# Ordering GpSimd's three instructions of a half turn in a macaron block: product first, pair sum and addition behind it

## The chip, the cores and the metric

The kernel runs on one core of one Trainium2 chip. The metric is device time in microseconds (us). The kernel before takes 1051.3 us, the median of three runs (1050.56 to 1051.88).

## The reference

The input is two sequences of 512 tokens with 512 features. Three layers follow one another, each with a layer norm in front and its result added to x: half a gated feed-forward network (FFN, 1792 inner features, int4 weights with group scales), a selective state-space layer, and the same half FFN again.

```
x = x + 0.5 * ffn(layernorm(x))        # silu(xn Wg) * (xn Wu) @ Wd
x = x + mamba(layernorm(x))
x = x + 0.5 * ffn(layernorm(x))

# mamba: u, gate = split(xn @ W_in); u = silu(conv(u) + b)
# dt, B, C = three RMS norms of u @ Wx; delta = softplus(dt @ Wdt + bias)
state = exp(delta * A) * state + (delta * u) * B      # per token, 1024 channels x 16 states
y     = sum over the 16 states of state * C
out   = ((y + u * D) * silu(gate)) @ W_out
```

The change touches two parts of the scan: the product (delta * u) * B, and the sum of state * C over the states.

## The kernel before

**Tiles and stages.** The 1024 tokens are cut into four chunks of 256 (two to a sequence). Each chunk goes through four stages: ffn layer 1, mamba (projection, convolution, B, C and delta), out (gate and output projection), ffn layer 2. `schedule` (L59) lists the 16 stages in one fixed order, and every engine has a program of its own that walks this list. Nothing is planned at run time: each engine issues its instructions in order, and semaphores tie the engines together.

**The scan in the background.** The scan of a chunk is cut into four passes of four states. A pass has four turns, each for two of the eight groups of 128 channels. A turn has two half turns h = 0 and 1, each for two states: so 8 half turns to a pass, 128 in all. Passes lie inside the stages of other chunks: an ffn stage carries up to two, an out or mamba stage up to one. For a half turn the engines do this:

- ScalarE makes the decays exp(delta * A) (`decay`, L526).
- GpSimd makes the product of delta * u and B for both groups and both states in one instruction of 128 x 1024 elements (`weigh`, L372). It has one buffer for each h, so the product for the next turn must wait until the two scans of the same h in this turn have read it (the semaphore `scan_s`).
- VectorE runs four scan instructions (`scan`, L765, in two pairs), which wait for the product (`w_s`), and multiplies the states by C (`times_c`, L780, twice).
- GpSimd adds the two states of a group (the pair sum, `add_up`, L381, which waits for both `times_c`, the semaphore `z_s`) and adds the result to y (L388, which counts `sum_s`).

**What orders GpSimd.** `turn` (L407) holds, for each h, `add_up` of this turn and then `weigh` of the next turn, or `weigh_next` in the last turn of a pass, which makes the product for the first turn of the pass behind it. `weigh_next` waits for the B rows of that pass and, at the first pass of a chunk, for delta * u (`du_s`). A pass in a mamba or out stage leaves its last half turn (`left`) to `finish`, which runs later: in a mamba stage at its end, behind the two norm instructions (`prepare`, L362 and L365) and the power for the RMS norms (L468); for an out stage in the stage behind it.

**Who waits for the sums.** `times_c` of a half turn waits until the pair of the same h one turn earlier has been added to y (`sum_s`), since both use one buffer. And in an out stage VectorE waits, ahead of its first scan, until all additions to y of that stage's chunk are done:

```
dve.wait_ge(sum_s, 2 * CHUNK_TURNS * (c + 1))   # L1067
```

The normalisation in front of some stages has its two GpSimd instructions (`norm_rstd`, L362 and L365) in the same queue behind all work of the pass before. Those of a stage that is not prepared earlier (mamba of chunks 1 and 3, ffn layer 2 of chunk 2) are waited for by ScalarE at once; those of mamba(2), ffn(1,3) and ffn(2,0) are issued at the end of the stage ahead.

**Other lines.** In a mamba stage VectorE also runs the convolution's taps (L946) and the silu products (L953); in ffn stages it forms h from TensorE's gate and up (L857, L866); L1007 and L1013 make delta and delta * u over 2048 elements; L1026 and L1031 are the gate and the final y in an out stage.

Of the kernel before, what the change touches and what calls it, by code (L numbers as in the profile page):

```python
# [128 lines left out]
def first(*values):  # L129

    return all(isinstance(v, int) and v == 0 for v in values)


def macaron_kernel(nc, x_in, gq, gs, uq, us, dq, ds_, wstream, convw, convb, wx, lnw, wdt, dtb, a_in, dpar, bc_dram, y_out):
    with ExitStack() as ctx:
# [214 lines left out]
        def _(g):  # L350
# [16 lines left out]
            def weigh(c, p, jj, h):  # L367

                G = CHUNK_TURNS * c + TURNS * p + jj
                if not first(G):  # L370
                    g.wait_ge(scan_s, 4 * G + (2 * h - 2))
                nc.gpsimd.tensor_tensor(wbuf[:, 2 * h:2 * h + 2, :, :],  # L372
                                        u2[:, c % 2, bass.ds(2 * jj, 2), :].unsqueeze(2).to_broadcast([P, 2, QN, T]),
                                        bcr[:, p % 2, 0, QN * h:QN * h + QN, :].unsqueeze(1).to_broadcast([P, 2, QN, T]),
                                        ALU.mult).then_inc(w_s[h], 1)

            def add_up(c, p, jj, h):

                G = CHUNK_TURNS * c + TURNS * p + jj
                g.wait_ge(z_s, 4 * G + (2 * h + 2))  # L380
                nc.gpsimd.tensor_tensor(zbuf[:, h, 0, :, :], zbuf[:, h, 0, :, :], zbuf[:, h, 1, :, :], ALU.add).then_inc(zz_s[h], 1)  # L381
                if p == 0 and h == 0:
                    g.wait_ge(yi_s, DT * (c + 1))
                g.wait_ge(zz_s[h], G + 1)
                if h:
                    g.wait_ge(sum_s, 2 * G + 1)
                yj = y2[:, c % 2, bass.ds(2 * jj, 2), :]
                nc.gpsimd.tensor_tensor(yj, yj, zbuf[:, h, 0, :, :], ALU.add).then_inc(sum_s, 1)  # L388

            def pass_start(c, p):  # L390
                g.wait_ge(bc_s[p % 2], 32 * ((PASSES * c + p) // 2 + 1))

            def weigh_next(c, p, h):

                if p + 1 < PASSES:
                    c, p = c, p + 1
                elif c + 1 < NC and h in (0, 1) and (c, p) in CROSSED:
                    c, p = c + 1, 0
                else:
                    return  # L400
                if h == 0:
                    if p == 0:
                        g.wait_ge(du_s, c + 1)
                    pass_start(c, p)
                weigh(c, p, 0, h)

            def turn(c, p, jj, left):  # L407
                if first(c, p, jj):
                    g.wait_ge(du_s, c + 1)
                    pass_start(c, p)  # L410
                    for h in (0, 1):
                        weigh(c, p, jj, h)
                last = isinstance(jj, int) and jj == TURNS - 1
                for h in (0, 1):
                    if last and left and h == 1:
                        return
                    add_up(c, p, jj, h)
                    if last:
                        weigh_next(c, p, h)
                    else:  # L420
                        weigh(c, p, jj + 1, h)

            def run_pass(pas, left=False):

                if pas:
                    turns(lambda jj: turn(pas[0], pas[1], jj, left))

            def finish(pas):
                if pas:
                    add_up(*pas, TURNS - 1, 1)  # L430
                    weigh_next(*pas, 1)

            def rest(stage):
                finish(REST.get(stage))
# [24 lines left out]
            def mamba(c, pas, nxt):  # L459
                if ("m", c) not in PREPARED:  # L460
                    norm_rstd(("m", c))
                rest(("m", c))
                run_pass(pas, True)
                prepare(nxt)
                g.wait_ge(ms_s, 2 * (c + 1))
                if c:
                    g.wait_ge(sn_s, 3 * TT * c)
                nc.gpsimd.tensor_tensor(rms[:], ms[:], neghalf[:, :].rearrange("p (a b) -> p a b", a=3), ALU.pow).then_inc(rms_s, 1)  # L468
                finish(pas)
# [800 lines left out]
```

## Time and profile before

| what | value |
| --- | --- |
| median of three runs | 1051.3 us |
| profiled execution, its own time | 1048.74 us |
| its span, first to last instruction | 1046.6 us |
| mean granted TensorE clock | 0.875 |
| TensorE matmul (PE) busy | 800.1 us, 76% |
| VectorE (DVE) busy | 805.4 us, 77% |
| GpSimd (POOL) busy | 675.3 us, 65% |
| ScalarE (ACT) busy | 431.6 us, 41% |

The shares are averages over 16 stages with different limits. The passes of the scan run from about 161 to 945 us of the span; before and behind them GpSimd has next to nothing to do. Stages are told apart below by their layer and chunk: ffn layer 1 of chunk 1 is ffn(1,1), and so on.

### The profile page before, as it was taken

How to read it: one execution, taken by the hardware profiler on the slowest of the kernel's cores; microseconds unless marked ns; L12 is line 12 of the kernel's file. 1: busy time of each engine (PE TensorE's matmuls, PEld its weight loads, DVE VectorE, ACT ScalarE, POOL GpSimd, SP SyncE). 2: the span in 40 equal slices, each digit the busy share in tenths (PEclk: the TensorE clock that was granted, in tenths of full speed). 3: DMA queues.
4: the chain of work that ended last, by engine and by line, in shares of the span. 5: the costliest groups of instructions: out<-in, count | busy, mean ns of one | idle time of the engine just before them, and what ended most of it. 6: DMA issues, size and time to landing. Idle time of an engine off the chain costs nothing.

```text
span 1046.6 us, 14734 instructions
## 1 busy us (share of the span) xinstructions
PE 800.1 (76%) x4104; PEld 548.6 (52%) x4104; DVE 805.4 (77%) x1554; ACT 431.6 (41%) x1019; POOL 675.3 (65%) x466
## 2 busy tenths in 40 slices
PE   3897799653589876517996869957979757989798
PEld 2665676342456544415654536636646434656465
DVE  5762628979999897999998989948889999993212
ACT  4222644343564443537643444426844433431100
POOL 3210107947599989557999989961789988990000
PEclk9998789776599998856999979987889987999899
DMA  9982310120101033201012320002010430004000
GB/s 319 320 272 80 91 44 0 41 61 20 42 1 40 33 111 109 70 1 42 1 40 93 116 74 29 12 11 83 31 41 0 131 98 33 0 1 140 1 0 20
DMA packets 40854, 69.43 MB, mean 66 GB/s; under 512 B 4032, under 2 KB 18624, under 8 KB 40800
## 3 DMA queue, kind: packets, MB, share of 16 engines
q1 hardware_dynamic: 40800, 68.82, 20.6%
q8 instruction: 20, 0.33, 0.1%
q14 instruction: 34, 0.28, 0.1%
HBM read 66.58 MB, written 2.23 MB: 66 GB/s over the span
## 4 chain that ended last, share of the span: by engine, by line
POOL 36%; PE 16%; DVE 10%; issue 7%; ACT 6%; DVEq 0%; POOLq 0%; ACTq 0%
POOL scanbuf L372 15%; POOL scanbuf L381 10%; POOL y L388 10%; PE gu L1117 4%; DVE st L765 4%; PE acc L1131 3%; PE gu L1219 2%; PE acc L1188 2%; ACT dA L526 2%; PE acc L1225 2%; DVE hT_f L946 2%; PE gu L1090 1%; DVE scanbuf L780 1%; DVE u L953 1%; POOL ln L362 1%
## 5 line engine op out<-in xcount | busy, mean ns | idle before, releaser
L372 POOL TENSOR_TENSOR scanbuf<-u,scanbuf 128x1024 f32<-128x1024 f32 x128 | 302.8, 2366 | 43.2 <-DVE u L1013 43.2
L526 ACT ACTIVATE dA<-delta,a_sb 128x256 f32<-128x256 f32 x512 | 219.9, 472 | 119.4 <-DVE st L765 119.0
L1131 PE MATMUL acc<-wd,hT_f 128*128 (+1 forms) x448 | 224.8, 629 | 44.9 <-DVE hT_f L866 44.8
L381 POOL TENSOR_TENSOR scanbuf<-scanbuf 128x512 f32<-128x512 f32 x128 | 174.3, 1362 | 87.2 <-DVE scanbuf L780 87.1
L1117 PE MATMUL gu<-xT_f,wg 128*128 128x256 f16 x1344 | 180.7, 289 | 17.2 <-POOL wu L456 8.1
L765 DVE TENSOR_TENSOR_SCAN st<-dA,carry,scanbuf 128x256 f32<-128x256 f32 x256 | 177.2, 742 | 20.8 <-POOL scanbuf L372 14.6
L1117 PEld LDWEIGHTS gu<-xT_f,wg 128*128 (+1 forms) x1344 | 138.0, 103 | 97.5 <-issue 72.3
L765 DVE TENSOR_TENSOR_SCAN st<-dA,scanbuf 128x256 f32<-128x256 f32 x256 | 161.7, 681 | 26.9 <-POOL scanbuf L372 18.6
L1117 PE MATMUL gu<-xT_f,wu 128*128 128x256 f16 x1344 | 171.2, 279 | 0.0
L388 POOL TENSOR_TENSOR y<-y,scanbuf 128x512 f32<-128x512 f32 x128 | 162.8, 1272 | 11.1
L780 DVE TENSOR_TENSOR scanbuf<-st,scanbuf 128x512 f32<-128x512 f32 x256 | 168.9, 679 | 1.1
L551 ACT ACTIVATE tbuf<-gu 128x256 f32<-128x256 f32 x112 | 43.1, 384 | 262.5 <-PE gu L1117 252.3
L1117 PEld LDWEIGHTS gu<-xT_f,wu 128*128 (+1 forms) x1344 | 135.1, 101 | 18.9
L1131 PEld LDWEIGHTS acc<-wd,hT_f 128*128 128x128 f32 x448 | 79.2, 195 | 121.5 <-issue 106.9
L857 DVE SCALAR_TENSOR_TENSOR tbuf<-tbuf,gu 128x256 f32<-128x256 f32 x112 | 46.4, 414 | 76.5 <-ACT tbuf L551 76.5
L362 POOL TENSOR_TENSOR ln<-ln,neghalf 128x1 f32<-128x1 f32 x32 | 17.1, 551 | 117.2 <-DVE ln L733 117.2
L1090 PE MATMUL gu<-ident,xn 128*128 128x128 f32 x128 | 27.7, 388 | 80.5 <-ACT xn L490 68.9
L1188 PE MATMUL acc<-xT_f,stream 128*128 128x256 f32 x256 | 68.9, 434 | 22.8 <-ACT hist L617 19.5
L1219 PE MATMUL gu<-xT_f,stream 128*128 128x256 f32 x256 | 64.7, 406 | 24.9 <-DVE y L1031 23.9
L1188 PEld LDWEIGHTS acc<-xT_f,stream 128*128 128x128 f32 x256 | 55.9, 223 | 34.6 <-issue 20.5
L1219 PEld LDWEIGHTS gu<-xT_f,stream 128*128 128x128 f32 x256 | 51.2, 204 | 42.1 <-issue 31.8
L1090 PEld LDWEIGHTS gu<-ident,xn 128*128 128x128 f32 x128 | 22.3, 203 | 90.8 <-issue 75.9
(80 smaller groups left out, 723.1 us busy)
## 6 DMA issues: line engine op xcount, KB each, us to landing
stream<-in_wstream SPq DMA_DIRECT2D x96, 256.0 KB, 2.6
scanbuf<-bc_scratch SPq DMA_DIRECT2D x32, 512.0 KB, 4.7
scanbuf<-in_gate_q SPq DMA_DIRECT2D x6, 512.0 KB, 5.4
scanbuf<-in_gate_s SPq DMA_DIRECT2D x6, 512.0 KB, 6.9
scanbuf<-in_up_q SPq DMA_DIRECT2D x6, 512.0 KB, 6.8
scanbuf<-in_up_s SPq DMA_DIRECT2D x6, 512.0 KB, 8.0
y<-in_down_q SPq DMA_DIRECT2D x12, 256.0 KB, 3.8
y<-in_down_s SPq DMA_DIRECT2D x12, 256.0 KB, 4.4
```

Of the source, the lines that this page charges most:

```text
L372: nc.gpsimd.tensor_tensor(wbuf[:, 2 * h:2 * h + 2, :, :], u2[:, c % 2, bass.ds(2 * jj, 2), :].unsqueeze(2).to_broadcast([P, 2, QN, T]), bc ...
L381: nc.gpsimd.tensor_tensor(zbuf[:, h, 0, :, :], zbuf[:, h, 0, :, :], zbuf[:, h, 1, :, :], ALU.add).then_inc(zz_s[h], 1)
L388: nc.gpsimd.tensor_tensor(yj, yj, zbuf[:, h, 0, :, :], ALU.add).then_inc(sum_s, 1)
L526: ins = nc.scalar.activation(dA[k % 2][:, i, :], tile(delta2[:, c % 2, :, :], j), ACT.Exp, scale=a_sb[:, p, bass.ds(j, 1), a:a + 1].rearra ...
L765: ins = nc.vector.tensor_tensor_scan(st[k % 2][:, i, :], dA[k % 2][:, i, :], wbuf[:, k, i, :], init, ALU.mult, ALU.add)
L780: nc.vector.tensor_tensor(zbuf[:, k // 2, :, k % 2, :], st[k % 2][:, :, :], bcr[:, p % 2, 1, cs:cs + QN, :], ALU.mult).then_inc(z_s, 1)
L857: nc.vector.scalar_tensor_tensor(tbuf[:, s, :], tbuf[:, s, :], 1.0, gu[s][:, 0, :], ALU.add, ALU.mult).then_inc(a_s, 1)
L1090: ins = nc.tensor.transpose(tp[tt][:, k * P:(k + 1) * P], xn[:, tt, k * P:(k + 1) * P], ident[:])
L1117: ins = nc.tensor.matmul(gu[s][:, which, :], w[:, a, k, bass.ds(it * 256 + s * P, P)], xT16[:, b, k, :], start=(k == 0 and a == b), stop=( ...
L1131: ins = nc.tensor.matmul(acc[tt][:, :], hT[:, s, tt * P:(tt + 1) * P], tile(wd, it * 2 + s), start=starts, stop=ends)
L1188: ins = nc.tensor.matmul(wi[j % 2][0], w[:, k * P:(k + 1) * P], xT[:, k, :], start=(k == 0), stop=(k == KH - 1))
L1219: ins = nc.tensor.matmul(gu[j % 2][:, 0, :], w[:, k * P:(k + 1) * P], xT[:, k, :], start=(k == 0), stop=(k == KH - 1))
```

## The change

For each half turn, GpSimd's instructions change places: the product for the same half of the next turn (the half turn two ahead) is issued before the pair sum and the addition to y of the present one. The same is done in `finish`. No instruction is added or removed, no wait is added or removed, and no other engine's program changes.

```
--- before.py
+++ after.py
@@ -414,11 +414,11 @@
                 for h in (0, 1):
                     if last and left and h == 1:
                         return
-                    add_up(c, p, jj, h)
                     if last:
                         weigh_next(c, p, h)
                     else:
                         weigh(c, p, jj + 1, h)
+                    add_up(c, p, jj, h)
 
             def run_pass(pas, left=False):
 
@@ -427,8 +427,8 @@
 
             def finish(pas):
                 if pas:
+                    weigh_next(*pas, 1)
                     add_up(*pas, TURNS - 1, 1)
-                    weigh_next(*pas, 1)
 
             def rest(stage):
                 finish(REST.get(stage))
```

## Rows read from the trace of the kernel before

**Rows 1.** Costliest groups, GpSimd: busy us, mean ns, idle us before

```profile
L372 POOL TENSOR_TENSOR scanbuf<-u,scanbuf 128x1024 f32<-128x1024 f32 x128 | 302.8, 2366 | 43.2 <-DVE u L1013 43.2
L381 POOL TENSOR_TENSOR scanbuf<-scanbuf 128x512 f32<-128x512 f32 x128 | 174.3, 1362 | 87.2 <-DVE scanbuf L780 87.1
L388 POOL TENSOR_TENSOR y<-y,scanbuf 128x512 f32<-128x512 f32 x128 | 162.8, 1272 | 11.1
```

**Rows 2.** Who waited for whom: total us, times, longest us

```profile
DVE st L765 <- POOL scanbuf L372: 33.2, 75, 2.0
```

**Rows 3.** Timeline, one half turn in ffn(1,2): start us, us, [idle before <-releaser]

```profile
339.23 1.26 POOL L381 TENSOR_TENSOR scanbuf<-scanbuf 128x512 f32<-128x512 f32 x1
...
344.11 1.26 POOL L381 TENSOR_TENSOR scanbuf<-scanbuf 128x512 f32<-128x512 f32 x1
...
344.18 1.28 DVE L765 TENSOR_TENSOR_SCAN st<-dA,scanbuf 128x256 f32<-128x256 f32 x2 [0.47 <-POOL scanbuf L372]
```

**Rows 4.** Timeline, first half turn and end of the pass in ffn(1,1)

```profile
165.41 1.27 DVE L765 TENSOR_TENSOR_SCAN st<-dA,scanbuf 128x256 f32<-128x256 f32 x2
...
167.99 1.27 POOL L381 TENSOR_TENSOR scanbuf<-scanbuf 128x512 f32<-128x512 f32 x1 [1.82 <-DVE scanbuf L780]
...
207.54 1.06 POOL L362 TENSOR_TENSOR ln<-ln,neghalf 128x1 f32<-128x1 f32 x2 [0.16 <-DVE ln L733]
```

**Rows 5.** Timeline, mamba(2): a turn of its middle, and its end

```profile
449.55 1.39 DVE L765 TENSOR_TENSOR_SCAN st<-dA,carry,scanbuf 128x256 f32<-128x256 f32 x2
...
451.75 1.26 POOL L381 TENSOR_TENSOR scanbuf<-scanbuf 128x512 f32<-128x512 f32 x1 [5.86 <-DVE scanbuf L780]
...
455.35 3.00 DVE L953 SCALAR_TENSOR_TENSOR u<-u,tbuf 128x256 f32<-128x256 f32 x2
...
459.44 2.52 POOL L372 TENSOR_TENSOR scanbuf<-u,scanbuf 128x1024 f32<-128x1024 f32 x1
...
466.92 0.73 DVE L953 SCALAR_TENSOR_TENSOR u<-u,hT_f 128x256 f32<-128x256 f32 x2
...
473.20 1.12 POOL L362 TENSOR_TENSOR ln<-ln,neghalf 128x1 f32<-128x1 f32 x2
```

**Rows 6.** L946 in mamba(2), mamba(3): stretch, us, DVE busy, clock, DMA, GB/s

```profile
404.00:481.00 77.00, 19.33 (x24) 0.65 0.14 44
691.00:736.00 45.00, 10.21 (x24) 0.72 0.23 71
```

**Rows 7.** Timeline, start of ffn(1,2), start and end of out(0)

```profile
286.16 1.27 POOL L381 TENSOR_TENSOR scanbuf<-scanbuf 128x512 f32<-128x512 f32 x1 [0.20 <-DVE scanbuf L780]
...
366.56 2.68 DVE L765 TENSOR_TENSOR_SCAN st<-dA,carry,scanbuf 128x256 f32<-128x256 f32 x4 [2.43 <-POOL y L388]
...
379.67 1.39 DVE L765 TENSOR_TENSOR_SCAN st<-dA,carry,scanbuf 128x256 f32<-128x256 f32 x2
...
406.75 1.07 POOL L362 TENSOR_TENSOR ln<-ln,neghalf 128x1 f32<-128x1 f32 x2
```

**Rows 8.** Timeline, start of ffn(1,3)

```profile
613.70 2.44 DVE L765 TENSOR_TENSOR_SCAN st<-dA,scanbuf 128x256 f32<-128x256 f32 x4 [0.34 <-ACT dA L526]
...
617.47 1.26 POOL L381 TENSOR_TENSOR scanbuf<-scanbuf 128x512 f32<-128x512 f32 x1 [1.73 <-DVE scanbuf L780]
```

**Rows 9.** Timeline, ffn(2,1) where the scan passes from chunk 2 to chunk 3

```profile
769.59 1.28 DVE L765 TENSOR_TENSOR_SCAN st<-dA,scanbuf 128x256 f32<-128x256 f32 x2 [0.48 <-POOL scanbuf L372]
...
775.96 2.34 POOL L372 TENSOR_TENSOR scanbuf<-u,scanbuf 128x1024 f32<-128x1024 f32 x1 [3.81 <-DVE u L1013]
```

**Rows 10.** Timeline, start of ffn(2,2), its last pair sum, first gate of out(3)

```profile
866.70 2.67 DVE L765 TENSOR_TENSOR_SCAN st<-dA,carry,scanbuf 128x256 f32<-128x256 f32 x4
...
870.62 1.26 POOL L381 TENSOR_TENSOR scanbuf<-scanbuf 128x512 f32<-128x512 f32 x1 [2.46 <-DVE scanbuf L780]
...
943.42 1.27 POOL L381 TENSOR_TENSOR scanbuf<-scanbuf 128x512 f32<-128x512 f32 x1 [1.74 <-DVE scanbuf L780]
...
946.06 0.43 DVE L1026 SCALAR_TENSOR_TENSOR gu<-tbuf,gu 128x256 f32<-128x256 f32 x1 [1.53 <-POOL y L388]
```

More of the change, by code:

```diff
@@ L416, in turn @@
                         return
-                    add_up(c, p, jj, h)
                     if last:
@@ L421, in turn @@
                         weigh(c, p, jj + 1, h)
+                    add_up(c, p, jj, h)
             def run_pass(pas, left=False):
@@ L429, in finish @@
                 if pas:
+                    weigh_next(*pas, 1)
                     add_up(*pas, TURNS - 1, 1)
-                    weigh_next(*pas, 1)
             def rest(stage):
```

## The prediction

> **What bounds the kernel now.** I read the page first, then the table of who waited for whom, then the timelines of GpSimd and VectorE side by side, stage by stage. The costliest groups give GpSimd's half turn: a product of 2.37 us, a pair sum of 1.27 (1.36 with the cases in which it was held up) and an addition of 1.27, so 4.9 us [rows 1]. The product group has idle time in front of it only for delta * u; the pair sum has 87.2 us, all for VectorE's `times_c` [rows 1]. VectorE's scans waited 33.2 us for the product in 75 places [rows 2].
>
> The timeline of an ffn stage shows how both fit together. From one pair sum to the next GpSimd takes 4.88 us without idle time (339.23 to 344.11), and VectorE waits 0.47 us for the product in the same half turn [rows 3]. So VectorE needs 4.4 us where GpSimd needs 4.9, and GpSimd sets the pace of every ffn stage that carries scans. A change of order leaves the 4.9 us as they are. What it can move is when such an unbroken stretch begins, how far VectorE runs ahead inside it, and what hangs on its last instruction. I therefore went through the places where a stretch begins or ends.
>
> **The change part by part.** No instruction is added. The product is now released by the second scan of its half, the pair sum needs the `times_c` behind it. In an unbroken stretch each product comes one sum and addition (2.5 us) earlier against VectorE, and each addition one product (2.37 us) later. The first is worth only VectorE's waits; the second costs only where somebody waits for an addition.
>
> *ffn(1,1).* The stretch begins with the pair sum at 167.99; the scans that release the product end at 165.41 + 1.27 = 166.68, so with 0.1 us for the semaphore (an estimate) GpSimd starts at 166.8, 1.2 us earlier. It runs unbroken to the norm of mamba(1), which is on the path and starts at 207.54 with 0.16 us of idle time [rows 4]. VectorE, with its waits of 0.47 gone, has that norm's operands earlier still. Gain 1.3 us. Bounds: nothing, and VectorE's waits here, six of 0.47 [rows 3], 2.8.
>
> *mamba(1) and mamba(2).* Here VectorE is the bound, and GpSimd can only be in its way. Two silu products take 0.73 us at 466.92, and 3.00 us at 455.35, where GpSimd is inside an unbroken string of sum, addition and product, twice, from 451.75 to 459.44 + 2.52 = 461.96 [rows 5]. The 24 taps take 19.33 us in mamba(2) and 10.21 us in mamba(3), which carries no scan [rows 6]. So each of these VectorE instructions stands behind one GpSimd instruction. Behind the change the string has the same six members and begins with the scans' end, 449.55 + 1.39 = 450.94, plus 0.1, instead of 451.75: 0.7 us earlier [rows 5]. VectorE's two silus and two taps still wait for four members of it and come out 0.7 us earlier. This holds for two turns of a stage: 1.4 us. In the turn ahead of them the string is broken in two; there the silus meet the product instead of the pair sum. The product starts some 1.4 us (two `times_c`, about twice the 0.81 us from 450.94 to 451.75, less the overlap) ahead of them and lasts 2.37, so the first silu waits about 1.0 us, against a wait of the same size that a later tap loses in part: loss 0.4. At the end, product and sum can start behind the silus at 466.92 + 0.73 and take 4.9 us, to 472.5, where the norm on the path started at 473.20: gain 0.7 [rows 5]. Together 1.7 us a stage, 3.4 for two. Bounds: the contention falls by half, (19.33 - 10.21) / 2 = 4.6 a stage gained [rows 6]; or every one of three silu groups a stage stands behind a whole product, 7.1 lost.
>
> The Trainium skill (SBUF — State Buffer, section on who interferes with whom) says that GpSimd and a VectorE instruction with two SBUF inputs take a shared pair of ports as an exclusive lock, and that whichever starts first holds it for its whole instruction. The 3.00 us against 0.73 [rows 5] agree with it. It speaks against this change: the longest GpSimd instruction now starts first. What that would cost is the first rival.
>
> *out(0) and out(1).* VectorE waits at L1067 for all additions of the chunk ahead of its first scan: 2.43 us at 366.56 [rows 7]. The last addition now stands behind one more product: +2.37. GpSimd's stretch, which began at 286.16 with 0.20 idle, starts about 0.9 earlier (the 0.20 and the 0.7 of the mamba stage's end). So the first scan moves to 368.0, 1.45 later, and all that ffn(1,2) gained for VectorE is waited away here. Inside out(0) the second turn's scans end at 379.67 + 1.39 + 1.45 = 382.5; from there GpSimd has five products and five sums, 24.5 us, to 407.1, where the norm on the path started at 406.75 [rows 7]. Loss 0.3, and the same in out(1): 0.6. Bounds: a gain of 0.9 (the late start hidden), and a loss of 2.37, each.
>
> *ffn(1,3).* The stretch starts with the scans' end, 613.70 + 2.44 + 0.1 = 616.2, not 617.47 [rows 8], and ends in the norm of mamba(3), again on the path. Gain 1.2. Bounds 0 and 3.9 (that and the 2.5 of lead).
>
> *ffn(2,1) and out(2).* At the crossing from chunk 2 to 3 the product waits for delta * u, and GpSimd sits idle 3.81 us in front of 775.96 [rows 9]. The pair sum and addition that filled part of this gap now queue behind that wait; the lead is lost there. Ahead of it VectorE loses four waits of at most 0.48 [rows 9], 1.5 us together, and delta * u comes that much earlier. In out(2) `times_c` comes about 1.8 us behind the start of its scans (1.39 [rows 7] and one short gate product), while the addition it needs ends 2.5 us behind the product: 0.6 given back. Gain 0.9. Bounds: a loss of 2.5 (sum and addition in full) and a gain of 1.5.
>
> *ffn(2,2) and out(3).* The stretch starts at 866.70 + 2.67 + 0.1 = 869.5, not 870.62: 1.1. The 1.74 us in front of the last pair sum go too, as its scans come 2.5 us earlier; no product follows here. The first gate of out(3) waits 1.53 us for exactly that last addition [rows 10], and TensorE runs on from it to the end. Gain 2.8. Bounds 1.1 and 3.6 (1.1 and 2.5).
>
> The sum: -1.3 - 3.4 + 0.6 - 1.2 - 0.9 - 2.8 = -9.0 us. Against the profiled execution's own 1048.74 (a span of 1046.6 and 2.1 around it) that is 1039.7. The median of the runs is 2.6 us above that execution, so I put the forecast at 1051.3 - 9.0 = 1042.3 us; its own range is 1038 to 1046.5.
>
> **The rivals.** *The product gets in VectorE's way (slower).* Place: the three silu groups of mamba(1) and mamba(2). Price: a whole product, 2.37, in front of each of six groups, 14.2 us in place of the 3.4 gained: -9.0 + 3.4 + 14.2 = +8.6, so 1059.9 us. It decides from 0.93 us a group on (the other gains of 5.6 over six). For it: 3.00 us against 0.73 [rows 5]. Against it: in the two later turns the silus come 4.4 us behind the scans that release the product, which is over by then.
>
> *Only GpSimd's pace counts (no change).* The stretches stay as long, the late start of both out stages (1.45 each) is kept to their end, the mamba stages give nothing, and only the earlier starts remain: -1.3 - 1.2 - 0.9 - 1.1 + 2.9 = -1.6, so 1049.7. For it: 4.88 us without a gap [rows 3]. Against it: out(0) has slack for GpSimd to catch up.
>
> *Less contention (faster still).* The mamba stages lose half of the taps' 9.1 us: -9.0 + 3.4 - 9.2 = -14.8, so 1036.5. For it: mamba(3) [rows 6]. Against it: the number of GpSimd instructions beside the taps stays the same.
>
> **How the numbers follow.** Forecast 0.50, product in the way 0.11, only pace 0.14, less contention 0.12, and 0.13 for a gain between 2 and 5 us, with some terms lost. A measurement of this kernel can tell about 0.2%, 2.1 us, from no change. So faster 0.75, same 0.14, slower 0.11. The range 1035 to 1050.5 leaves out the slower case and the ends of the others, about 0.2.
>
> **What would show it.** In the changed trace the scans' wait for the product falls from 33.2 us to under 15, and what remains lies in ffn(1,2), ffn(2,0), ffn(1,3) and ffn(2,2). GpSimd's idle time moves from the pair sum to the product, whose releaser is then the scan. The first scan of out(0) waits 6 us or more for L388, where it was 2.43. mamba(1) and mamba(2) are each 1 to 2 us shorter, and from the first gate of out(3) to the end nothing changes. The prediction is wrong if the taps of mamba(2) rise above 19.33 us or its silu groups above 3.00, or if out(0) ends more than 2 us later against its ffn stage's begin.

## The result, and the profile after

The kernel after takes 1048.25 us (median of eight runs, 1047.31 to 1051.08), the kernel before on the same chip 1051.12 (1050.56 to 1051.88). The ratio is 0.9977, 95% interval 0.9966 to 0.9988: a gain of 2.9 us by the medians and 2.4 by the ratio (0.0023 x 1051), where the forecast was 9.0. The profiled execution of after took 1050.07 us (span 1047.9, granted clock 0.859), 1.8 above its median; that of before was 2.4 below its own. So the two traces differ by +1.3 us where the medians differ by -2.9, and only differences inside the stages can be read from them.

The page's costliest groups of after, GpSimd alone (busy us, mean ns, then idle time before them), answer to [rows 1]:

```profile
L372 POOL TENSOR_TENSOR scanbuf<-u,scanbuf 128x1024 f32<-128x1024 f32 x128 | 307.0, 2399 | 128.5 <-DVE st L765 80.1
L381 POOL TENSOR_TENSOR scanbuf<-scanbuf 128x512 f32<-128x512 f32 x128 | 169.8, 1327 | 1.0 <-DVE scanbuf L780 1.0
L388 POOL TENSOR_TENSOR y<-y,scanbuf 128x512 f32<-128x512 f32 x128 | 162.8, 1272 | 11.1
```

The idle time has moved from the pair sum (87.2 before) to the product, and what ends it is the scan. That is the change at work. The table of who waited for whom, VectorE's scans (total us, times, longest), answers to [rows 2]:

```profile
DVE st L765 <- POOL scanbuf L372: 12.7, 24, 2.0
DVE st L765 <- issue: 12.7, 7, 5.9
...
DVE st L765 <- POOL y L388: 5.7, 1, 5.7
```

The scans' waits for the product fell from 33.2 to 12.7 us, 20.5 less. Beside them stand two long ones, 5.7 and 5.9 us: the wait at L1067 at the head of out(0) and of out(1). The second has no releaser by name, but it is the same instruction at the same place (571.02, below).

Where the time went, stage by stage, from the start of one norm's first GpSimd instruction (L362) to that of another, in both profiled executions:

| stretch | L362 at its end, before / after | forecast | after less before |
| --- | --- | --- | --- |
| ffn(1,1) | 207.54 / 207.74 | -1.3 | -1.6 |
| mamba(1) | 272.10 / 271.79 | -1.7 | -0.5 |
| ffn(1,2), out(0) | 406.75 / 406.92 | +0.3 | +0.5 |
| mamba(2) | 473.20 / 472.24 | -1.7 | -1.1 |
| ffn(2,0), out(1) | 607.79 / 609.93 | +0.3 | +3.1 |
| ffn(1,3) | 695.67 / 696.56 | -1.2 | -1.3 |
| mamba(3) | 724.09 / 725.30 | 0 | +0.3 |
| ffn(2,1), out(2) | 857.60 / 862.58 | -0.9 | +3.8 |
| ffn(2,2), out(3) | 974.63 / 975.75 | -2.8 | -3.9 |

(The first starts at 90.40 and 92.23 and has mamba(0) in it; what lies ahead is not touched by the change and differed by 1.8 us. So places in two traces are compared below by their distance from the L362 at the start of their stretch.) Such differences scatter: e9 below, with the order of before, has 1.2 us more in mamba(1). Two rows stand out of that: ffn(2,0) with out(1), and ffn(2,1) with out(2), 2.8 and 4.7 us worse than forecast.

**The delta line meets the product.** Both stretches hold a chunk's L1007 and L1013 (2048 elements each, both inputs in SBUF). The timeline of ffn(2,0) around L1007, before (start us, duration, engine and line, [idle before <- releaser]):

```profile
504.82 2.37 POOL L372 TENSOR_TENSOR scanbuf<-u,scanbuf 128x1024 f32<-128x1024 f32 x1
...
506.43 2.90 DVE L1007 TENSOR_TENSOR delta<-delta,y 128x2048 f32<-128x2048 f32 x1
...
511.44 2.79 PE L1131 MATMUL acc<-wd,hT_f 128*128 x4 [2.12 <-DVE hT_f L866]
```

and after:

```profile
504.97 2.36 POOL L372 TENSOR_TENSOR scanbuf<-u,scanbuf 128x1024 f32<-128x1024 f32 x1
505.27 4.21 DVE L1007 TENSOR_TENSOR delta<-delta,y 128x2048 f32<-128x2048 f32 x1
507.29 3.32 POOL L381 TENSOR_TENSOR scanbuf<-scanbuf 128x512 f32<-128x512 f32 x1
...
511.59 3.78 PE L1131 MATMUL acc<-wd,hT_f 128*128 x4 [3.98 <-DVE hT_f L866]
```

Counted from the L362 of this stretch (473.20 and 472.24), VectorE comes to L1007 after 33.03 us, before after 33.23: 0.20 sooner. But it now comes 0.30 us behind the start of a product, not 1.61, and stands until that product ends (504.97 + 2.36 = 507.33). It is another product than in before: the one for the first half of turn 3, which the scan just ahead of L1007 now releases, and which in before came only at 511.76, behind pair sum and addition. So L1007 ends 1.1 us later in its stretch than before, and what lead there was is gone. In ffn(2,1) it is the same, 4.29 us for 3.01:

```profile
757.64 2.36 POOL L372 TENSOR_TENSOR scanbuf<-u,scanbuf 128x1024 f32<-128x1024 f32 x1
...
757.86 4.29 DVE L1007 TENSOR_TENSOR delta<-delta,y 128x2048 f32<-128x2048 f32 x1
```

In ffn(1,2) VectorE was 0.07 us the earlier one, and the product stood instead:

```profile
304.40 2.28 DVE L1007 TENSOR_TENSOR delta<-delta,y 128x2048 f32<-128x2048 f32 x1
...
304.47 4.42 POOL L372 TENSOR_TENSOR scanbuf<-u,scanbuf 128x1024 f32<-128x1024 f32 x1
```

The Trainium skill (SBUF — State Buffer, section on who interferes with whom) has the rule: a VectorE instruction with two SBUF inputs contends with a GpSimd instruction that reads SBUF, and the pair of ports that they share is an exclusive lock. These three cases agree with it, from both sides. The scans and `times_c`, which have one input in PSUM, show no such delay: a `times_c` at 337.75 in before took its usual 0.68 us inside a product that ran from 336.91 to 339.27.

TensorE meanwhile waits 3.98 us for h, before 2.12. Stretches of the trace (us, PE busy and count, granted clock, DMA share, GB/s), before and then after:

```profile
509.40:511.40 2.00, 0.00 (x0) 1.00 0.00 0
511.50:514.00 2.50, 2.50 (x4) 0.69 0.00 0
```

```profile
507.60:511.50 3.90, 0.02 (x1) 0.88 0.00 0
511.60:515.10 3.50, 3.50 (x4) 0.50 0.00 0
515.20:517.30 2.10, 2.10 (x12) 0.50 0.02 4
```

Behind the longer gap the matmuls ran at half the clock, the lower of its two levels, and took 3.78 us instead of 2.79. So VectorE has its next gate late: it comes to L1013 after 52.20 us of the stretch, before after 49.95. In ffn(1,2), where L1007 came first, it comes 1.1 us sooner than before (48.45 and 49.57).

**The head of an out stage.** Around the start of out(0) and of out(1) after:

```profile
366.05 1.26 POOL L388 TENSOR_TENSOR y<-y,scanbuf 128x512 f32<-128x512 f32 x1
...
367.60 2.68 DVE L765 TENSOR_TENSOR_SCAN st<-dA,carry,scanbuf 128x256 f32<-128x256 f32 x4 [5.71 <-POOL y L388]
...
370.37 2.35 POOL L372 TENSOR_TENSOR scanbuf<-u,scanbuf 128x1024 f32<-128x1024 f32 x1 [3.05 <-DVE st L765]
...
571.02 2.44 DVE L765 TENSOR_TENSOR_SCAN st<-dA,scanbuf 128x256 f32<-128x256 f32 x4 [5.86 <-issue]
...
573.54 2.35 POOL L372 TENSOR_TENSOR scanbuf<-u,scanbuf 128x1024 f32<-128x1024 f32 x1 [3.06 <-DVE st L765]
```

VectorE waits for GpSimd's last addition, 5.71 us where it was 2.43 [rows 7] (the prediction had put it at 6 or more), and then GpSimd, which sets the pace, waits 3.05 us for VectorE's first scans. Each stands for the other in turn, and whatever lead VectorE had won in the ffn stage ends here.

### The profile page after: what moved, and what is told of

It reads as the page before. It is cut to its first block, busy times and chain, and to the rows that moved or that the text cites. A ratio compares the mean times of both kernels' runs of the same rounds, so it can differ in the third digit from the quotient of the medians.

```text
span 1047.9 us, 14734 instructions
## 1 busy us (share of the span) xinstructions
PE 807.5 (77%) x4104; PEld 558.3 (53%) x4104; DVE 799.3 (76%) x1554; ACT 430.2 (41%) x1019; POOL 672.7 (64%) x466
## 4 chain that ended last, share of the span: by engine, by line
POOL 27%; PE 18%; DVE 13%; issue 12%; ACT 6%; DVEq 0%; POOLq 0%; ACTq 0%
POOL scanbuf L372 10%; POOL scanbuf L381 8%; POOL y L388 8%; DVE st L765 5%; PE gu L1117 5%; PE acc L1131 4%; PE gu L1219 3%; PE acc L1188 2%; ACT dA L526 2%; PE gu L1090 2%; DVE u L953 2%; DVE hT_f L946 1%; PE acc L1225 1%; DVE scanbuf L780 1%; POOL ln L362 1%
## 5 line engine op out<-in xcount | busy, mean ns | idle before, releaser
L372 POOL TENSOR_TENSOR scanbuf<-u,scanbuf 128x1024 f32<-128x1024 f32 x128 | 307.0, 2399 | 128.5 <-DVE st L765 80.1
L1117 PE MATMUL gu<-xT_f,wu 128*128 128x256 f16 x1344 | 174.7, 282 | 0.0
L381 POOL TENSOR_TENSOR scanbuf<-scanbuf 128x512 f32<-128x512 f32 x128 | 169.8, 1327 | 1.0 <-DVE scanbuf L780 1.0
L1117 PEld LDWEIGHTS gu<-xT_f,wu 128*128 (+1 forms) x1344 | 136.6, 102 | 20.5
L1090 PE MATMUL gu<-ident,xn 128*128 128x128 f32 x128 | 29.9, 411 | 82.8 <-ACT xn L490 72.2
L362 POOL TENSOR_TENSOR ln<-ln,neghalf 128x1 f32<-128x1 f32 x32 | 17.1, 551 | 118.0 <-DVE ln L733 118.0
L1219 PE MATMUL gu<-xT_f,stream 128*128 128x256 f32 x256 | 68.1, 424 | 27.2 <-DVE y L1031 26.8
L1219 PEld LDWEIGHTS gu<-xT_f,stream 128*128 128x128 f32 x256 | 54.2, 215 | 44.2 <-issue 34.9
L1090 PEld LDWEIGHTS gu<-ident,xn 128*128 128x128 f32 x128 | 24.0, 215 | 92.3 <-issue 78.4
```

The source lines that it names most:

```text
L372: nc.gpsimd.tensor_tensor(wbuf[:, 2 * h:2 * h + 2, :, :], u2[:, c % 2, bass.ds(2 * jj, 2), :].unsqueeze(2).to_broadcast([P, 2, QN, T]), bc ...
L1090: ins = nc.tensor.transpose(tp[tt][:, k * P:(k + 1) * P], xn[:, tt, k * P:(k + 1) * P], ident[:])
L1117: ins = nc.tensor.matmul(gu[s][:, which, :], w[:, a, k, bass.ds(it * 256 + s * P, P)], xT16[:, b, k, :], start=(k == 0 and a == b), stop=( ...
L1219: ins = nc.tensor.matmul(gu[j % 2][:, 0, :], w[:, k * P:(k + 1) * P], xT[:, k, :], start=(k == 0), stop=(k == KH - 1))
```

## The experiments

Theory A: the delta lines held by a product cost the time. Theory B: the last addition of a chunk, one product later, costs it through the wait at L1067 and in the crossing of ffn(2,1). Each run stands beside the kernel before on the same chip, 1050.5 to 1050.8 us; after itself was measured beside 1051.1, so a difference of medians between two kernels also holds some tenths of a us between their chips. What the stretches gained or lost against before, in the profiled executions:

| kernel | median us | ffn(1,2), out(0) | ffn(2,0), out(1) | ffn(2,1), out(2) |
| --- | --- | --- | --- | --- |
| after | 1048.3 | +0.5 | +3.1 | +3.8 |
| e1 products held | 1045.0 | +0.4 | +1.2 | +0.3 |
| e3 last turn sums first | 1042.5 | -2.2 | +0.6 | +0.3 |
| e4 both | 1035.6 | -1.4 | -1.3 | -2.0 |
| e5 wait moved | 1034.2 | -4.8 | -2.9 | +2.4 |
| e10 wait moved, products held | 1032.9 | -4.6 | -4.1 | +0.3 |
| e9 before, wait moved | 1048.6 | -1.1 | -1.0 | 0.0 |

**e1: products held until the delta lines are through.** The edit to after, in the first pass of ffn(1,2), ffn(2,0) and ffn(2,1):

```
+                    if tail is not None and (jj, h) == (2, 0):
+                        g.wait_ge(delta_s, tail + 1)
+                    if tail is not None and (jj, h) == (3, 1):
+                        g.wait_ge(du_s, tail + 1)
```

> The changed kernel, in which GpSimd waits for delta before the product that follows the first half of turn 2, and for delta * u before the last product of the pass, in the pass beside which VectorE makes delta (L1007) and delta * u (L1013). Theory A (the lead that the change gives VectorE is lost where L1007 and L1013 meet a product already running and wait for its end; in ffn(2,0) and ffn(2,1) L1007 took 4.21 and 4.29 us instead of 2.90 and 3.01): L1007 and L1013 fall to about 2.3 us each, TensorE's gap behind L1007 shrinks, and the time is about 1043 us (1041 to 1045), 4 to 6 below the changed kernel's 1048.25. Theory B (the lead is lost only at the wait of an out stage for all additions, L1067): the ffn stages end earlier, the out stages start when they did, and the time stays within 1.5 us of 1048.25.

Measured 1045.0 us (1043.2 to 1045.6), ratio 0.9943 (0.9930 to 0.9956). Its timeline in ffn(2,0):

```profile
502.60 2.28 DVE L1007 TENSOR_TENSOR delta<-delta,y 128x2048 f32<-128x2048 f32 x1
...
504.97 2.36 POOL L372 TENSOR_TENSOR scanbuf<-u,scanbuf 128x1024 f32<-128x1024 f32 x1 [2.61 <-DVE delta L1007]
```

GpSimd now idles 2.61 us, and the kernel is 3.2 us faster than after. All L1007 take 2.28 us; L1013 still takes up to 3.16. The stretch with out(1) comes back by 1.9 us, that with out(2) by 3.5. Theory A holds for 3.2 us, at the slow end of what it had put; at the head of out(1) VectorE now waits 7.42 us (5.86 in after), so part of the lead that the hold saves is waited away there.

**e2: the old order in those three passes alone** (`early=(layer, c) not in TAIL`, with sums first where it is false).

> The changed kernel with the order of before (sums first) in the three passes beside which VectorE makes delta, the first passes of ffn(1,2), ffn(2,0) and ffn(2,1); everywhere else the product first. Theory A: L1007 goes back to some 2.9 to 3.0 us in all three, TensorE's clock does not fall there; ffn(1,2), where the changed kernel's L1007 took 2.28, loses its luck: about 1046.5 us (1045 to 1048). Theory B: a little worse than the changed kernel, 1048.5 to 1050, as three passes lose their lead.

Measured 1044.7 us, ratio 0.9932 (0.9919 to 0.9946): 3.6 faster than after. The delta lines are back at what they took before (2.89 in ffn(2,0), 3.00 in ffn(2,1)). Theory A put this at 1046.5, B at 1048.5 or more, so A came nearer, though the time lies below what either had put. But the pass of ffn(2,1) is the last of chunk 2, and the old order there takes away a part of B's cause too: that stretch gains most (4.4 us against after), and e2 alone does not part the two.

**e3: sums first in the last turn of a chunk's last pass alone.**

```
+                    if last and p == PASSES - 1:
+                        add_up(c, p, jj, h)
+                        weigh_next(c, p, h)
+                        continue
```

> The changed kernel with the sums first in the last turn of the last pass of a chunk only, so that the last addition of chunks 0 and 1 no longer stands behind one more product, and at the crossing to chunk 3 the sums fill the wait for delta * u. Theory B: the first scan of out(0) and out(1) starts up to 2.4 us earlier and the crossing gives up to 2.5: about 1043.5 us (1042 to 1046). Theory A: the out stages gain 1 to 2 us each at most, the lock's loss in ffn(2,0) and ffn(2,1) stays: about 1046 us (1045 to 1048).

Measured 1042.5 us, ratio 0.9924 (0.9911 to 0.9936): 5.7 faster than after, with L1007 still at up to 4.29 us. VectorE's waits at the heads of out(0) and out(1) fall from 5.71 and 5.86 us to 3.40 and 3.53, and GpSimd's at the crossing to chunk 3 from 9.08 to 4.64. Theory B holds too. By the medians it is the larger of the two, but the intervals of e1 and e3 overlap a little.

**e4: both edits.**

> Both edits: the waits of GpSimd for delta and delta * u in the passes beside which they are made, and the sums first in the last turn of a chunk's last pass. If the two losses are separate, their gains add: with theory A about 1040.5 us (1038 to 1043); if theory B alone holds, as the kernel with the last turn alone changed.

Measured 1035.6 us, ratio 0.9854 (0.9840 to 0.9869). The gain of 12.7 over after is more than 3.2 + 5.7.

**e5: the wait at L1067 moved behind the scans,** from ahead of the first scan to ahead of the first final y, which is what reads the sums:

```
+                    if first(jj, s):
+                        dve.wait_ge(sum_s, 2 * CHUNK_TURNS * (c + 1))
...
-                dve.wait_ge(sum_s, 2 * CHUNK_TURNS * (c + 1))
```

> The changed kernel with one wait of VectorE moved: in an out stage the wait for all additions to y (L1067) stands ahead of the first final y, no longer ahead of the first scan. Theory B (part of the loss is the last addition of a chunk, which stands one product later while VectorE waits for it at the head of the out stage): the first scans of out(0) and out(1) start right behind the stage's beginning, the waits of up to 5.9 us there are gone, and GpSimd's gap of 3.06 us in out(1) shrinks: 1042, within 1040 to 1045. Rival (only VectorE's held-up delta lines cost time, and GpSimd catches up what it waits in out): within 1.5 us of the changed kernel's 1048.3.

Measured 1034.2 us (1034.1 to 1036.7), ratio 0.9845 (0.9821 to 0.9869). I had expected 1042: I had counted the waits of 5.9 us, and not what they set off. Its timeline at the head of out(0):

```profile
359.72 1.27 POOL L388 TENSOR_TENSOR y<-y,scanbuf 128x512 f32<-128x512 f32 x1
360.23 2.67 DVE L765 TENSOR_TENSOR_SCAN st<-dA,carry,scanbuf 128x256 f32<-128x256 f32 x4
360.94 2.35 POOL L372 TENSOR_TENSOR scanbuf<-u,scanbuf 128x1024 f32<-128x1024 f32 x1
```

The scans run while the last addition does, the next product follows without a gap, and VectorE keeps its lead into out(0), which ends 5.3 us earlier against the start of ffn(1,2) than in after. The delta lines are still held here (up to 4.31 us), and ffn(2,1) with out(2) still loses 2.4.

**e6: e4 with that wait moved.**

> The combined kernel (products of GpSimd held until L1007 and L1013 are through, sums first in the last turn of a chunk; 1035.6) with the wait of the out stages moved as well. In the combined kernel VectorE still waits 5.1 us for an addition at the head of one out stage. If that wait is on the path: 1031.5, within 1029 to 1034. If GpSimd's pace alone sets these stages: within 1 us of 1035.6.

Measured 1030.6 us, ratio 0.9804 (0.9780 to 0.9828), inside what was expected.

**e7: product first in the mamba stages alone,** the order of before everywhere else.

> Product first in the passes that lie in mamba stages alone, sums first as in the kernel before everywhere else. This takes the mamba term by itself, against the kernel before of the same chip (1050.8 to 1051.1). My prediction's term: -3.4, so about 1047.5. From the two traces' milestones (-0.5 in mamba(1), -1.1 in mamba(2)): -1.6, so about 1049.3. The rival by which the product gets in the way of the silus: 1053 or more.

Measured 1050.7 us, ratio 0.9995 (0.9978 to 1.0011): by itself the mamba part gives between -2.3 and +1.2 us, so not the 3.4 of the forecast.

**e8: e4, and the product of h = 1 in mamba(1) and mamba(2) held until the silus are through.**

```
+                    if left and ("m", tail) in STAGES and h == 1:
+                        g.wait_ge(us_s, DT * tail + 2 * jj + 2)
```

> The combined kernel (1035.6) with one more wait of GpSimd in mamba(1) and mamba(2): the product of h = 1 waits until VectorE's silu products of that turn are through. If the silus that stand behind a product (29.3 us in all after the change, 21.4 before) are what halves the gain of the mamba stages, their time falls and the kernel gains 1 to 3 us: 1032.5 to 1034.5. If the taps behind them take back what the silus win, within 1 us of 1035.6; if GpSimd's later product makes the stage's end later, 1037 or more.

Measured 1032.2 us, ratio 0.9816 (0.9790 to 0.9841), 3.4 below e4. VectorE's silus (L953) and taps (L946), all four mamba stages (busy us, mean ns | idle before), in before:

```profile
L946 DVE SCALAR_TENSOR_TENSOR hT_f<-xn,convw_sb,hT_f 128x256 f32<-128x256 f32 x48 | 32.5, 724 | 0.1
L946 DVE SCALAR_TENSOR_TENSOR tbuf<-ur,convw_sb,tbuf 128x256 f32<-128x256 f32 x48 | 26.7, 607 | 38.2 <-ACT tbuf L625 38.0
...
L953 DVE SCALAR_TENSOR_TENSOR u<-u,hT_f 128x256 f32<-128x256 f32 x16 | 10.8, 705 | 0.4
L953 DVE SCALAR_TENSOR_TENSOR u<-u,tbuf 128x256 f32<-128x256 f32 x16 | 10.6, 702 | 3.3 <-ACT u L631 3.3
```

in after:

```profile
L946 DVE SCALAR_TENSOR_TENSOR hT_f<-xn,convw_sb,hT_f 128x256 f32<-128x256 f32 x48 | 26.6, 600 | 0.1
L946 DVE SCALAR_TENSOR_TENSOR tbuf<-ur,convw_sb,tbuf 128x256 f32<-128x256 f32 x48 | 24.5, 561 | 46.9 <-ACT tbuf L625 46.8
...
L953 DVE SCALAR_TENSOR_TENSOR u<-u,tbuf 128x256 f32<-128x256 f32 x16 | 15.7, 1023 | 3.3 <-ACT u L631 3.3
L953 DVE SCALAR_TENSOR_TENSOR u<-u,hT_f 128x256 f32<-128x256 f32 x16 | 13.6, 882 | 0.4
```

in e4, from which e8 differs by that one wait, the silus alone (its taps have 26.6 and 24.5 us as in after):

```profile
L953 DVE SCALAR_TENSOR_TENSOR u<-u,hT_f 128x256 f32<-128x256 f32 x16 | 15.8, 1016 | 0.4
L953 DVE SCALAR_TENSOR_TENSOR u<-u,tbuf 128x256 f32<-128x256 f32 x16 | 15.7, 1022 | 3.2 <-ACT u L631 3.2
```

and in e8:

```profile
L946 DVE SCALAR_TENSOR_TENSOR hT_f<-xn,convw_sb,hT_f 128x256 f32<-128x256 f32 x48 | 33.0, 736 | 0.1
L946 DVE SCALAR_TENSOR_TENSOR tbuf<-ur,convw_sb,tbuf 128x256 f32<-128x256 f32 x48 | 26.9, 613 | 43.9 <-ACT tbuf L625 43.7
...
L953 DVE SCALAR_TENSOR_TENSOR u<-u,hT_f 128x256 f32<-128x256 f32 x16 | 11.5, 748 | 0.4
...
L953 DVE SCALAR_TENSOR_TENSOR u<-u,tbuf 128x256 f32<-128x256 f32 x16 | 7.0, 477 | 3.3 <-ACT u L631 3.3
```

The change moved contention from the taps (59.2 to 51.1 us) to the silus (21.4 to 29.3), and the sum stayed: 80.6 and 80.4. In e4 it is 82.6 (silus 31.5, taps 51.1) and in e8 78.4 (18.5 and 59.9): the hold sends the contention back to the taps, and VectorE is busy 4.2 us less. In the traces mamba(1) and mamba(2) are 2.9 and 2.8 us shorter in e8 than in e4, so the gain lies where the edit is. Whether it comes from the smaller sum, or from TensorE, which waits for the silus, having them sooner, was not parted. By the medians it is 3.4 us; the intervals of e4 and e8 just touch.

**e9: the kernel before with only the wait at L1067 moved,** the control for e5.

> The kernel before, with only the wait of the out stages moved (from ahead of the first scan to ahead of the first final y); the order of GpSimd's instructions is untouched. This parts two readings of the changed kernel with that wait moved (1034.2, a gain of 14 over the changed kernel). If the new order makes most of the gain and the old place of the wait takes it back: here only the waits of 2.4 and 2.6 us in out(0) and out(1) can go, 1047 to 1050. If the moved wait is worth the same under either order, and the order is worth 2.9 throughout: 1035 to 1039.

Measured 1048.6 us, ratio 0.9981 (0.9971 to 0.9991): 1.9 us. So the wait in its old place costs the old order 1.9 us and the new one 14.0; with the wait moved, the change of order is worth 14.4 us (1048.6 to 1034.2), not 2.9. The first scans of out(0) in e9:

```profile
367.74 2.67 DVE L765 TENSOR_TENSOR_SCAN st<-dA,carry,scanbuf 128x256 f32<-128x256 f32 x4
```

From the L362 of ffn(1,2) to these scans it is 94.46 us in before and 93.28 in e9 (367.74 - 274.46), but 95.81 in after and 89.79 in e5 (360.23 - 270.44). So the moved wait brings the scans 1.2 us forward under the old order and 6.0 under the new: without the lead of the new order there is little for the wait to take.

**e10: e5 with the products held as in e1.**

> The changed kernel with the moved wait (1034.2) and with GpSimd's products held until VectorE's two delta lines (L1007, L1013) are through; the last turn of a chunk keeps the product first. If the held-up delta lines cost what they did with the wait in its old place (3.2 us): 1031, within 1029.5 to 1032.5. If they cost only because GpSimd's last addition was already late: within 1 us of 1034.2. If putting sums first in the last turn still matters with the wait moved, this stays above the 1030.6 of the kernel that has both.

Measured 1032.9 us, ratio 0.9832 (0.9820 to 0.9845), 1.3 below e5, the intervals overlapping. The two stretches gain 1.2 and 2.1 us in the traces; how much of it reaches the end is not settled. e6, with sums first in the last turn too, lies 2.3 lower still.

**e11: all of it,** e6 with the silus first as in e8.

> The kernel of 1030.6 (products held, sums first in a chunk's last turn, wait moved) with the product of h = 1 in mamba(1) and mamba(2) also held until the silu products are through, which gave 3.4 us without the moved wait (1035.6 to 1032.2). If both gains stand side by side: 1027, within 1025.5 to 1028.5. If the moved wait already holds what the silus give: 1030 or more.

Measured 1027.6 us (1026.2 to 1029.5), ratio 0.9788 (0.9775 to 0.9800). This is the best version: 22.9 us below the kernel before, and 20.7 below the kernel after.

**e12: e5 with sums first in the mamba stages.**

> The changed kernel with the moved wait (1034.2), with sums first again in the passes of the mamba stages alone. It takes the mamba term where the head of an out stage can't take it back. My prediction's term of 3.4: 1037.6. The segments of the traces (1.6): 1035.8. If the silus behind a product cost as much as the rest gains: within 1 us of 1034.2. If the product first is a loss in mamba stages: 1033 or less.

Measured 1039.6 us, ratio 0.9894 (0.9879 to 0.9908): 5.4 above e5. With the wait moved the product first in the mamba stages gains more than forecast (3.4). In the traces mamba(1) and mamba(2) are 1.8 and 2.9 us longer in e12 than in e5, so most of the 5.4 lies in these stages themselves. By itself (e7) the order gains nothing that can be told, though mamba(2) is 2.4 us shorter in its trace than in before (mamba(1) is the same). What takes it back there was not found.

## Why the prediction was off

**What was right.** The bound, GpSimd's pace in the ffn stages, and the method of looking only at where stretches begin and end. ffn(1,1): forecast -1.3, measured -1.6. ffn(1,3): -1.2 and -1.3. In both the stretch begins at GpSimd as described: its first instruction comes 1.4 and 1.3 us earlier. ffn(1,2) with out(0): +0.3 and +0.5; the first scan of out(0) was put 1.45 us later and came 1.35 later in its stretch. That this term came out and the same one of out(1) did not is in part luck: L1007 of ffn(1,2) began 0.07 us ahead of a product, and nothing in the prediction looked at that. The sentence that "all that ffn(1,2) gained for VectorE is waited away here" was the most important of the prediction. ffn(2,2): the last pair sum came 2.9 us earlier against the norm of out(3) (forecast 2.8):

```profile
870.02 1.07 POOL L362 TENSOR_TENSOR ln<-ln,neghalf 128x1 f32<-128x1 f32 x2 [0.16 <-DVE ln L733]
...
943.75 1.27 POOL L381 TENSOR_TENSOR scanbuf<-scanbuf 128x512 f32<-128x512 f32 x1
...
947.18 0.43 DVE L1026 SCALAR_TENSOR_TENSOR gu<-tbuf,gu 128x256 f32<-128x256 f32 x1 [1.50 <-ACT tbuf L699]
```

before 943.42 - 866.79 = 76.63, after 943.75 - 870.02 = 73.73 (the 866.79 is the norm's start before). The first gate came only 2.1 us earlier, since ScalarE is late next, 1.50 us. From that gate to the last norm (974.63 and 975.75) it is 28.57 us in both, as the prediction said. So this term of 2.8 was worth 2.1. The other 1.8 of the 3.9 us in the table lie ahead of that norm, and no term had them. A small instruction of the norm, L731, stood beside a product there and no longer does (before, then after):

```profile
864.62 2.05 DVE L731 TENSOR_SCALAR ln<-mv 128x2 f32<-128x2 f32 x1
```

```profile
869.60 0.29 DVE L731 TENSOR_SCALAR ln<-mv 128x2 f32<-128x2 f32 x1
```

**The step that failed first** is the opening one of the change part by part: "the first is worth only VectorE's waits; the second costs only where somebody waits for an addition". It leaves out that a product which starts earlier stands in VectorE's way elsewhere. I priced the lock for three silu groups a mamba stage, and for no instruction of an ffn stage, although L1007 and L1013 are VectorE's longest there, with two SBUF inputs. The terms it spoiled: "the same in out(1)", +0.3 for a measured +3.1, of which e1 gives back 1.9; and ffn(2,1) with out(2), -0.9 for +3.8, of which e1 gives back 3.5. Some 1.2 us of that +3.8 are probably scatter of the profiled execution and not the order: VectorE comes to L1013 after 51.59 us of the stretch in after, but after 50.42 and 50.30 in e3 and e5, which have the same order up to there (before: 49.51). The trace of before had the sign of it: L1007 at 2.90 us in ffn(2,0), where that of chunk 0, which no scan accompanies, took 2.29.

**The second** is in the same ffn(2,1) term. "The lead is lost there" was said, with the sum and addition in full (2.5 us) only as its bound. After:

```profile
768.91 1.27 POOL L388 TENSOR_TENSOR y<-y,scanbuf 128x512 f32<-128x512 f32 x1
...
779.25 2.34 POOL L372 TENSOR_TENSOR scanbuf<-u,scanbuf 128x1024 f32<-128x1024 f32 x1 [9.08 <-DVE u L1013]
```

The idle time ahead of that product is 9.08 us, 5.3 more than the 3.81 in [rows 9]. Of this 2.1 are L1013 coming later in its stretch, which belongs to the first step; the other 3.2 are GpSimd coming to the wait earlier, 2.5 of them the sum and addition that now queue behind it. e3 puts these first and takes 3.5 us of the stretch back, e1 as much, and both together 5.7; each figure may hold the 1.2 us named above.

**The third** is the mamba term, -3.4: in the two traces -1.6, alone (e7) a gain of no more than 2.3. The loss at the silus was put at 0.4 us a stage; their busy time rose by 7.9 us, about 4 a stage, and the taps fell by as much (19.33 in [rows 6]; 15.33 in mamba(2) after). Two terms of the wrong size cancelled. By its own test, silu groups of mamba(2) above 3.00 us, the prediction failed here: two groups take 3.38 and 3.36. (One had 3.03 before already, so 3.00 was too sharp a mark.)

**And the sum:** the terms were added as if each held by itself. The runs show that they don't: the mamba order is worth nothing that can be told alone and 5.4 us in e5; e1 and e3 give 3.2 and 5.7 apart, 12.7 together. Any lead meets the wait at L1067 in out(0) and out(1), and it decides what is left of it.

The forecast's own range, 1038 to 1046.5, ends 1.8 us below what was measured. The measured gain lies in the band "between 2 and 5 us, with some terms lost", which had 0.13. Of the rivals, that of only GpSimd's pace (1049.7) came nearest, and it named the late out stages. That the product gets in VectorE's way happened, at another place than the one named, and did not turn the sign.

## What to carry to other kernels

When an instruction of the pace-making engine is moved ahead, list every long instruction with two SBUF inputs of the engine that shares ports with it, in every stage, and compare their start times to some tenths of a us: the lead that is won may be spent there. Then look for the coarse waits that a lead runs into, such as one for "all additions of the chunk" at a stage's head; a wait that costs 1.9 us under one order cost 14 under another, and it could stand some instructions later. Test the moved wait with the old order and with the new, for neither edit shows its worth by itself.

## What the runs showed of the hardware

Which of L1007 and the product stands is decided by a few tenths of a us: with VectorE 0.07 us ahead L1007 took 2.28 us and the product 4.42; with the product 0.30 or 0.22 us ahead they took 2.36 and 4.21, and 2.36 and 4.29.

A gap of 2.12 us ahead of four down matmuls left TensorE's granted clock at 0.69 and their time at 2.79 us; one of 3.98 us at 0.50 and 3.78. So in these two stretches TensorE's gap while it waits for VectorE cost time twice, and the longer one more.
